# Running the first batch of an attention and feed-forward block in two halves

**Trace summary.** One profiled execution on the slowest core, in us unless ns is written; L12 is line 12 of the kernel. 1 busy time (PEld: TensorE's weight loads), 2 busy tenths in 40 slices (PEclk: granted clock), 3 DMA queues, 4 the chain that ended last, 5 costly groups with the idle time before them and its releaser, 6 DMA issues.

```text
span 434.3 us, 7092 instructions
## 1 busy us (share of the span) xinstructions
PE 417.3 (96%) x2408; PEld 238.5 (55%) x2408; DVE 300.5 (69%) x690; ACT 199.9 (46%) x330; POOL 93.8 (22%) x120
## 2 busy tenths in 40 slices
PE   6768899999999999999999999999999999999997
PEld 3335544576456844575456744575456744574445
DVE  5798967875968588776959587776959584645112
ACT  2266259134943278135943278135943278114110
POOL 3678502230025002320115002320124001000000
PEclk9787999999999999999999999999999999999999
DMA  4801421323141031423141041323140040001001
GB/s 121 254 2 43 150 75 50 98 64 93 64 142 52 26 146 49 97 72 91 57 143 48 25 145 49 97 72 97 48 97 0 25 146 0 2 24 74 0 0 50
DMA packets 28256, 31.36 MB, mean 72 GB/s; under 512 B 9544, under 2 KB 24016, under 8 KB 28240
## 3 DMA queue, kind: packets, MB, share of 16 engines
q1 hardware_dynamic: 28080, 31.14, 23.0%
q10 hardware_dynamic: 160, 0.01, 0.0%
HBM read 22.68 MB, written 4.26 MB: 62 GB/s over the span
## 4 chain that ended last, share of the span: by engine, by line
PE 88%; POOL 6%; DMA 2%; issue 1%; DVE 1%; SPq 1%; ACT 0%; POOLq 0%
PE fbank L1149 64%; PE fbank L1173 13%; PE mbank L1122 5%; PE mbank L1090 4%; DMA k_bits<-L_ffn_k_dram 2%; PE mbank L1133 2%; POOL w L466 2%; POOL w L439 1%; POOL x_biased L422 1%; POOL w L474 1%; DVE xn L829 1%; POOL w L436 1%; POOL w_minus L436 1%; POOL dist L414 0%; PE fbank L1090 0%
## 5 line engine op out<-in xcount | busy, mean ns | idle before, releaser
L1149 PE MATMUL fbank<-r,w 128*128 128x512 f16 x1024 | 224.6, 379 | 0.0
L1149 PEld LDWEIGHTS fbank<-r,w 128*128 128x128 f16 x1024 | 100.3, 98 | 117.8
L571 ACT ACTIVATE r<-fbank 128x512 f16<-128x512 f32 x128 | 75.3, 594 | 151.3 <-PE fbank L1149 151.3
L843 DVE SCALAR_TENSOR_TENSOR r<-fbank,r 128x512 f16<-128x512 f32 x128 | 87.5, 688 | 58.8 <-ACT r L571 58.8
L1173 PE MATMUL fbank<-w,r 128*128 128x256 f16 x512 | 59.2, 273 | 0.0
L1149 PE MATMUL fbank<-h_t,w 128*128 128x512 f16 x256 | 56.6, 379 | 0.0
L414 POOL TENSOR_TENSOR dist<-dist,causal 128x128 f32<-128x128 f32 x32 | 13.7, 459 | 188.1 <-ACT dist L543 188.1
L1173 PEld LDWEIGHTS fbank<-w,r 128*128 128x128 f16 x512 | 50.0, 98 | 6.1 <-DVE r L843 0.2
L1149 PEld LDWEIGHTS fbank<-h_t,w 128*128 128x128 f16 x256 | 25.0, 98 | 28.6 <-DVE h_t L836 0.3
L537 ACT ACTIVATE square<-coords_wide,pos_neg 128x128 f32<-128x128 f32 (+3 forms) x56 | 36.5, 726 | 5.0 <-DMA coords_wide<-coords_dram 4.9
L1122 PE MATMUL mbank<-v,probs_hi 128*128 128x257 f16 x160 | 27.5, 273 | 1.9 <-DVE probs_lo L793 1.4
(11 more groups left out here) (128 smaller groups left out, 373.4 us busy)
## 6 DMA issues: line engine op xcount, KB each, us to landing
coords_wide<-coords_dram SPq DMA_DIRECT2D x7, 768.0 KB, 4.6
x_keep<-L_attn_x_dram SPq DMA_DIRECT2D x8, 512.0 KB, 5.4
x_cur<-x_new SPq DMA_DIRECT2D x8, 512.0 KB, 2.9
out_dram<-y SPq DMA_DIRECT2D x15, 256.0 KB, 2.2
x_in<-L_attn_x_dram SPq DMA_DIRECT2D x7, 512.0 KB, 3.5
x_t<-L_attn_x_turned_dram SPq DMA_DIRECT2D x6, 512.0 KB, 3.3
norm_wide<-norms_dram SPq DMA_DIRECT2D x6, 512.0 KB, 4.5
k_bits<-L_ffn_k_dram SPq DMA_DIRECT2D x1, 1024.0 KB, 10.0
```

The costliest lines, as they stand in the source:

```text
L571: nc.scalar.activation(r[:, 0, use % NF, :], fbank[use % FBANKS][:, :], ACT.Relu)\
L843: nc.vector.scalar_tensor_tensor(out=r[:, 1, use % NF, :], in0=fbank[use % FBANKS][:, :], scalar=0.0, in1=r[:, 0, use % NF, :], op0=ALU.ma ...
L1149: last = nc.tensor.matmul(fbank[use % FBANKS][:, :], weights[:, k, m * P:(m + 1) * P], source[:, part, k, :], start=(k == 0 and part == 0) ...
```

**Old kernel.**

- median of 3 runs: 436.87 us (435.54 to 437.41)
- the profiled execution, its own time: 436.11 us
- its span in the trace: 434.3 us
- TensorE (PE) busy: 417.3 us (96%)
- VectorE (DVE) busy: 300.5 us (69%)
- ScalarE (ACT) busy: 199.9 us (46%)
- GpSimd (POOL) busy: 93.8 us (22%)
- TensorE busy, 30 to 40 us: 6.06 of 10 us, granted clock 0.66
- TensorE busy, 60 to 65 us: 5.00 of 5 us, granted clock 1.00

**Task.**

```python
h = layernorm(x)
V = h @ wv.T + bv                        # 16 heads of 16
pos = h @ w3d.T + b3d                    # three coordinates per token
dist = pairwise_l2(pos)                  # 512 x 512, the same for all heads
attn = softmax(causal(-dist / 4))
x = x + (attn @ V) @ wo.T + bo
h = concat([layernorm(x), -layernorm(x)])        # 512 features
h = 2 * relu(s0 * (h @ sign(k0)))        # 1024 features; sign: +1 or -1 from booleans
h = 2 * relu(s1 * (h @ sign(k1)))        # 1024 features
x = x + s2 * (h @ sign(k2))              # 256 features
```

**Modification.** Batch 0 runs in two halves of 256 tokens. Score pieces are laid out by half: 384 columns for the first (256 and 128), 896 for the second. Its coordinates are spread straight from the normalised tokens, with a weight column broadcast as the stationary factor. In batch 0's feed-forward a bank holds two feature tiles of 256 tokens (a "pair"), so layers 0 and 1 have four uses of a bank each per half. Batch 1's normalised tokens come, as those of later batches, from a turned copy in HBM and norms spread by DMA, no longer from transposes on TensorE. The loop starts at batch 1. Lines that only follow from this (semaphore counts, load order) are left out here.

```diff
+    HT = NT // 2
+    HS = SEQ // 2
+    PAIRS = NF // 2
+    HALF_USES = USES // 2
...
+            def spread_coords(half):
+                at = slice(half * HS, half * HS + HS)
+                for j in range(COORDS):
+                    for c in range(ND):
+                        for a, b in PASSES:
+                            last = nc.tensor.matmul(coord_bank[j][:, at],
+                                                    wvo[:, b, c, D + j:D + j + 1].to_broadcast([P, P]),
+                                                    xn1_t[:, a, c, at], ...)
...
+            def first_hidden(half, use, weights, source, k_tiles, tiles=(0, 1)):
+                at = slice(half * HS, half * HS + HS)
+                slot = half * HALF_USES + use
+                bank = fbank[slot % FBANKS]
+                if 0 in tiles:
+                    pe.wait_ge(bank_free, slot + 1)
+                for s in tiles:
+                    m = 2 * (use % PAIRS) + s
+                    for k in range(k_tiles):
+                        if weights is w0 and m == 0:
+                            pe.wait_ge(h_done, half * ND + k + 1)
+                        if weights is w1 and m == 0:
+                            pe.wait_ge(bank_free, half * HALF_USES + k // 2 + 1 + FBANKS)
+                        for part in range(2):
+                            last = nc.tensor.matmul(bank[:, s * HS:(s + 1) * HS], weights[:, k, m * P:(m + 1) * P],
+                                                    source[:, part, k, at], ...)
+                if 1 in tiles:
+                    last.then_inc(bank_summed, 1)
```

TensorE's order, from the first feed-forward on:

```diff
+            first_turn_xn2(0)
+            pe.wait_ge(w0_made, ND)
+            first_layer0(0, 0)
+            pe.wait_ge(v_done, NT)
+            first_layer0(0, 1)
+            first_layer0(0, 2)
+            pe.wait_ge(squares_done, squares_before(1))
+            pe.wait_ge(first_z_squares_done, 2)
+            first_layer0(0, 3)
+            pe.wait_ge(w1_made, NF)
+            first_layer1(0, 0)
+            first_layer1(0, 1)
+            pe.wait_ge(probs_done, 2)
+            pe.wait_ge(h_done, ND)
+            for qt in range(HT, NT):
+                first_attend(qt)
+            first_layer1(0, 2)
+            first_layer1(0, 3)
...
+            sum_positions(mbank[0], range(NT))
+            first_layer1(0, 4)
+            first_layer1(0, 5)
+            pe.wait_ge(pos_done, 2 * NT)
+            values(1, 0, D)
+            pe.wait_ge(x1_done, NT)
+            values(1, 1, D)
+            first_layer1(0, 6)
+            values(1, 2, D)
+            values(1, 3, D)
+            first_layer1(0, 7)
+            pe.wait_ge(w2_made, 2)
+            first_layer2(0, 0)
+            pe.wait_ge(v_done, 2 * NT)
+            first_turn_xn2(1)
+            first_layer2(0, 1)
+
+            for pair in range(PAIRS):
+                first_layer0(1, pair)
+            for m in range(4):
+                first_layer1(1, m)
+            attend(1, 0)
+            attend(1, 1)
+            first_layer1(1, 4)
+            attend(1, 2)
+            attend(1, 3)
+            for m in range(5, NF):
+                first_layer1(1, m)
+            pe.wait_ge(x1_done, 2 * NT)
+            turn_xn2(1)
+            first_layer2(1, 0)
...
+            first_layer2(1, 1)
```

ScalarE's order in the same stretch:

```diff
+            first_distance(1)
+            first_h_hi(0)
+            first_exponent(1)
+            first_probs_high(1)
+            w1_tile(NF - 1)
+
+            for use in range(PAIRS + 1):
+                first_relu_hi(0, use)
+            xn1_hi(1)
...
+            squares(1, 3)
+            squares(1, 2)
+            first_h_hi(1)
+            squares(1, 1)
+            squares(1, 0)
+            first_relu_hi(1, 0)
+            first_relu_hi(1, 1)
+            first_relu_hi(1, 2)
+            distance(1, 0)
+            distance(1, 1)
+            exponent(1, 0)
+            exponent(1, 1)
+            probs_high(1)
+            first_relu_hi(1, 3)
+            for use in range(PAIRS, 2 * PAIRS):
+                first_relu_hi(1, use)
```

VectorE's:

```diff
+            first_ln2_var(0)
+            first_sums(1)
+            first_normalize2(0)
+            v_lo(0, 2, late_v_banks)
+            v_lo(0, 3, late_v_banks)
+            first_h_lo(0)
...
+            first_relu_lo(0, 0)
+            first_probs_low(1)
+            for use in range(1, PAIRS):
+                first_relu_lo(0, use)
+            normalize1_t(1)
+            first_relu_lo(0, PAIRS)
+            xn1_lo(1)
...
+            z_squares(1)
+            for use in range(3):
+                first_relu_lo(1, use)
+            sums(1, 0)
+            sums(1, 1)
+            first_relu_lo(1, 3)
+            ln1_stats(2)
+            ln1_var(2)
+            probs_low(1)
```

More of the change, by code:

```diff
@@ L181, in block_kernel @@
         k0_loaded = sem("k0_loaded")
-        k1_loaded = sem("k1_loaded")
+        k1_loaded = [sem(f"k1_loaded{half}") for half in range(2)]
         k2_loaded = sem("k2_loaded")
@@ L337, in store_y @@
             def store_y(n, half):
-                sp.wait_ge(bank_free, n * USES + 2 * NF + half + 1 + FBANKS)
+                if isinstance(n, int) and n == 0:
+                    sp.wait_ge(bank_free, (half + 1) * HALF_USES + FBANKS)
+                else:
+                    sp.wait_ge(bank_free, n * USES + 2 * NF + half + 1 + FBANKS)
                 t = 2 * half
@@ L380, in move_on @@
                 move_x1(n)
-            body(0, True, True)
+            store_y(0, 0)
+            load_x(3)
+            spread_norm(2)
+            load_keep(2)
+            load_x_t(3)
+            store_coords(2)
+            load_coords(2)
+            store_y(0, 1)
             with sp.Fori(1, BATCHES - 3) as n:
@@ L452, in _ @@
             rstd1_of(0)
-            pool.wait_ge(filled, 4)
+            normalize1_late()
+            pool.wait_ge(filled, 3)
             nc.gpsimd.affine_select(out=causal[:, :], in_=causal[:, :], compare_op=ALU.is_ge, fill=FAR, base=0,
                                     pattern=[[1, P]], channel_multiplier=-1).then_inc(consts_made, 1)
[L456 to L463, removed]
+            pool.wait_ge(k0_loaded, 16)
             pool.wait_ge(factors_made, 3)
[L465 to L469, removed]
             w0_tile(0)
+            w0_tile(1)
+            pool.wait_ge(consts_made, 1)
+            first_mask(0)
+            w1_tile(0)
+            w1_tile(1)
+            pool.wait_ge(keep_loaded, 16)
+            pool.wait_ge(v_bias_made, 1)
+            first_bias(0)
+            rstd1_of(1)
+            w1_tile(2)
+            rstd2_of_half(0)
+            w1_tile(3)
+            first_mask(1)
+            w1_tile(4)
+            first_bias(1)
             pool.wait_ge(k2_loaded, 16)
@@ L490, in body @@
                 rstd2_of(n + 1)
-            with pool.Fori(0, BATCHES - 2) as n:
+            body(0, True)
+            with pool.Fori(1, BATCHES - 2) as n:
                 body(n, True)
@@ L517, in v_hi, with first_squares @@
                                      scale=V_SCALE / (XN_SCALE * W_SCALE)).then_inc(v_hi_done, 1)
[L519 to L533, removed]
+            def first_squares(half):
+                act.wait_ge(pos_neg_done, half + 1)
+                for c in range(COORDS - 1):
+                    act.wait_ge(coords_spread, half * COORDS + c + 1)
+                    for kt, q, n in PIECES[half]:
+                        at = piece_at(half, kt)
+                        nc.scalar.activation(square[:, c, at:at + n], coord_bank[c][:, q:q + n], ACT.Square,
+                                             bias=pos_neg[:, kt, c:c + 1], scale=factors[:, 1, 1:2])\
+                            .then_inc(squares_done, 1)
@@ new lines, in first_probs_high, with w1_tile @@
+            def first_probs_high(half):
+                act.wait_ge(exp_done, half + 1)
+                at = slice(HALF_AT[half], HALF_AT[half + 1])
+                nc.scalar.activation(probs_hi[:, at], probs[:, at], ACT.Copy, scale=E_SCALE).then_inc(probs_hi_done, 1)
+            def w1_tile(c):
+                act.wait_ge(k1_loaded[2 * c // NF], 16)
+                nc.scalar.activation(w1[:, c, :], k1_bits[:, c, :], ACT.Identity, bias=w_factors[:, 2:3],
+                                     scale=w_factors[:, 1:2]).then_inc(w1_made, 1)
@@ L622, in body @@
+            distance(1, 1)
[5 more added lines that the diff above has]
+                first_relu_hi(1, use)
+            xn1_hi(2)
+            h_hi(1)
+            for t in range(NT):
+                v_hi(2, t)
             def body(n, attention, ahead):
@@ L650, in body @@
                         v_hi(n + 2, t)
-            with act.Fori(0, BATCHES - 2) as n:
+            with act.Fori(1, BATCHES - 2) as n:
                 body(n, True, True)
@@ L823, in normalize2, with scale2, first_normalize2 @@
+            def scale2(t):
+                nc.vector.tensor_scalar(xn2[:, t, :], x1_new[:, t, :], mean2[:, t:t + 1], rstd2[:, t:t + 1],
```

(150 more changed lines are left out.)

606 lines of the change are left out of this document (330 added, 276 removed).

**Predicted.** TensorE was taken to bound the kernel once the feed-forward runs, with a latency chain of small steps before it. The sum -13 + 2 + 6 + 4 + 9 = 8 us over 436.87 gave 444 us, range 436 to 450.

**Outcome.** Slower: a run takes 4.5% more time than it did.

The changed kernel takes 456.0 us (median of 4 runs, 455.27 to 458.43); the kernel before took 437.14 us beside it. The ratio is 1.0447, with a 95% interval of 1.0398 to 1.0495: 19 us slower. The profiled execution took 455.27 us, its span is 453.5 us against 434.3.

A forecast was written before the change was run, and what follows sets the result against it.

The forecast's parts named there:

- The start: Latency chain before TensorE's first feed-forward matmul: the first half of 256 tokens starts it at about 40 us, 13 us earlier.
- The work that moves into the dense stretch and the shorter matmuls: In the feed-forward: second half's attention, second batch's values and coordinate sums add about 6 us, 320 short matmuls about 2.
- The second half's fourth relu behind the second batch's scores: Second half, layer 0 to 1: some 12 us of score chain against about 2 us of ready matmuls; 9 to 10 idle.
- The first half's relus behind the second half's exponential, its low part and a weight tile: First half, layer 0 to 1: the last relu pair stands behind these steps, about 4 us of TensorE idle.
- two joints hold TensorE: Layer 0 to layer 1 in each half: TensorE idles about 4 us in the first, 9 to 10 in the second.
- a little at a lower clock: After the second half's 9 to 10 us idle: a small extra loss at a lower clock, given no size.
- The other side of the forecast: First half starts near 36 us, joints cost only 2 and 6 us: about 434 us; faster by over 0.5%: 0.17.

**Why the prediction was wrong.**

The forecast was 444 us, from 436 to 450; measured were 456.0. The direction was right, and so was the largest of the waits; the loss came out at 19 us in place of 8, because a third wait was not foreseen.

The main cause of the 19 us: in the first batch's feed-forward, cut in halves, TensorE now has to wait at the joints between layers. From its first feed-forward matmul to the second batch's it idles 16.0 us, where before it idled none, and it is busy 15.0 us longer, against a start that is only 11.7 us earlier. With nothing changed but the order of steps on ScalarE and VectorE at three of these joints, so that what TensorE waits for comes first, the kernel fell from 456.0 to 444.8 us. So more than half of the loss is the order of the steps.

- The start. Forecast 13 us earlier, measured 11.7 (first feed-forward matmul at 41.29 in place of 52.98 us). Part of the difference was not foreseen: the load of the value bias now stands behind three loads of scales, lands at 8.8 us, and TensorE waits 4.65 us for it at the very start. How much of the 1.3 us is due to that was not tested.
- The work that moves into the dense stretch and the shorter matmuls. Forecast 8 us together. Of the 15.0 us more busy time some 7 are what three stretches at a lower clock took too long: 36 matmuls 6.67 us, 52 matmuls 7.12, and 8 transposes with 16 matmuls 5.40, where 4.0, 5.7 and 2.8 us would do at the 0.110 us that a 256-column matmul takes at the full clock and the 1.03 us of 8 transposes in the kernel before. The other 8, by subtraction, are this term, so its sum was right. Its split was not: the 2 us for shorter matmuls are under 1 us at the full clock (320 x 0.110 = 35.2 us against 160 x 0.216 = 34.6, the 0.216 from 32 matmuls in 6.91 us before), and that the sum fits all the same is in part luck.
- The second half's fourth relu behind the second batch's scores. Forecast 9 to 10 us of idle, measured 8.37, and 1.4 us more for the 52 matmuls at the lower clock behind it. It is the largest wait: with that relu ahead of the scores the kernel took 450.7 us, and with the scores cut to 8 columns and the order left as it was 449.7 us. The gain is less than the wait because 3.0 us come back before the second batch's attention, which needs the scores a little later anyway. The sums ran in 0.94 + 0.96 + 0.69 + 0.69 us with GpSimd quiet, shorter than the rows of the start that the forecast used (2.22 and 1.67); what made them shorter was not tested.
- The first half's relus behind the second half's exponential, its low part and a weight tile. Forecast about 4 us of idle; the stretch took 7.84 us for matmuls that take 4.0 at the full clock, 1.2 us of it idle and 2.7 us the clock. The wait is right all the same: with 18 more matmuls on the identity ahead, layer 0 ran at a clock of 1.00 and TensorE idled 3.7 us for these relus. The pair that came last for TensorE was the second, not the last one as forecast: its VectorE part stood behind the low part of the second half's probabilities, which VectorE began at 46.68 us, and started at 48.40. The Trainium skill, "PSUM — Partial Sum Buffer", section "Engine vs sequencer instructions", says that the queues of ScalarE, VectorE and GpSimd are strictly first in, first out. The trace agrees: in the second half TensorE had summed the fourth relu's bank by 78.2 us, and ScalarE began that relu at 86.99, behind the score chain.

The step that failed is the claim that two joints hold TensorE, the relus behind the score steps in each half. There was a third, which the sum put at nothing, and it cost 7.0 us (9.83 us for 2.8 us of matmuls, 4.4 of it idle): layer 2 of the second half stands behind the second batch's transposes, and those wait for its second layer norm. In the kernel before, 6.91 us of layer 1 (32 matmuls of 512 columns) lay between the last attention matmul and these transposes, and nothing waited. Now three tiles of 256 columns give 5.24 us, so TensorE was through at 105.96 us, while two of the residuals that the layer norm needs stood behind a relu pair that ScalarE began only at 102.5 us. With those steps put first and nothing else changed, the wait fell from 4.4 to 0.7 us and the kernel from 456.0 to 452.5 us. Of the 11.3 us between the forecast loss of 8 and the 19.3 of the trace, this joint is 7.0; smaller waits that the sum did not have are 2.0, the later start 1.3, and the longest wait with the slow matmuls behind it 0.8 over the forecast 9. I had looked at the score chain of the second batch and not followed the chain on to its layer norm.

The second failing is one of size: the forecast had "a little at a lower clock" behind the second half's wait alone. There it was 1.4 us, but three stretches together lost 6.7 us to it, 5.3 of them inside the first half's joint and the third one, counted above. Each came behind a stretch in which TensorE did little or nothing (busy 1.35 us of the 5.29 before the first, idle for 8.37 and 3.73 us before the others): the granted clock was 0.66 from the first half's layer 0 to the end of its wait, 0.81 over the 52 matmuls behind the longest wait, 0.50 (1.2 of 2.4 GHz) at the second batch's transposes. With matmuls that compute nothing put into the idle time, the kernel took 454.2 us, only 1.8 less: the waits themselves stayed, and one slow stretch moved behind another wait. So the lower clock is not the main loss. It does not follow from the joints alone, though: with the three joints reordered the first half's layer 0 still took 5.31 us at 0.65, where it takes 3.7 at 1.00.

The other side of the forecast does not add up: with a start near 36 us and joints of 2 and 6 us its own terms give -17 + 2 + 6 + 2 + 6 = -1, about 436 us and not 434.

What mending these joints did not give back was shown too. With the joints reordered and the second batch's scores cut to 8 columns, the kernel took 441.3 us, ratio 1.0126 (1.0088 to 1.0163). Its start is 11.8 us earlier and its busy time in the stretch 11.5 us longer. 5.7 us of idle are left in it. Little of a gain was there to be had: the halves don't make attention work vanish, they move it from a time when TensorE was not the bound (before 52.98 us it was busy 38.7 us, 15.5 of them with matmuls on the identity that compute nothing) into one when it was. As an estimate from these numbers, with no new wait and no slow stretch at all the change would win the 11.7 us of the start less the 8.3 of work, 3.4 us. Whether an order exists that wins was not tried.

**What to carry to other kernels.**

Cutting a batch in halves to start the bound engine earlier also cuts the work that covers each dependency (here layer 0 from 6.9 us to 3.7 at the full clock, and the work before the second batch's transposes from 6.91 to 5.24): list every joint of the half (layer to layer, norm to transposes, scores to attention) and compare the chain of the other engines with the matmuls ready at that point, not only at the most conspicuous one. On engines that run their queue in order, put the step that the bound engine waits for first, and the next batch's long chain behind it. And count work moved from the start into a stretch where an engine was 100% busy at its full price.

**What the runs showed that was not expected.**

- TensorE's clock fell with a delay. With matmuls put ahead of the first half's transposes, layer 0 ran at 1.00, then TensorE idled 3.7 of 4.3 us with the clock still at 1.00, and the 30 matmuls after that ran at 0.67. The Trainium skill, "TensorE: Matmul & The Clock Gate", section "What's actually happening", says that the slow clock is the default and that activity releases it. The trace agrees: the 32 matmuls of this layer 0 took 3.69 us at 1.00 with 18 more matmuls ahead of them, and 6.24 us in the changed kernel without these.
- A table load of ScalarE took 1.28 us, and the exponential followed at 84.47 us, 0.02 us after its end: no other cost of the switch shows here.
